# Two message-passing layers on one core: the sum of product and gathered rows goes to PSUM in place of the gather slot

## The edit

For even tiles VectorE writes the sum of product and rows back to the product's PSUM bank, and relu and low part read it there. So the gather into an even slot waits for the addition in place of the low part, and the product into an even bank waits for the low part of the tile that held the bank, four tiles back, in place of its addition. (`whole` is never true of an even tile.)

```diff
@@ gather
                 if t >= RAW and odd(t):
                     pool.wait_ge(placed[L], (t - RAW) // 2 + 1)
                 elif t >= RAW:
-                    pool.wait_ge(low[L], lows(L, t - RAW + 1))
+                    pool.wait_ge(added[L], (t - RAW) // 2 + 1)
@@ edge_product
                 if odd(t):
 
                     pe.wait_ge(placed[L], i + 1)
-                else:
-
-                    wait(pe, added[L], i - ADD_BANKS + 1)
+                elif i >= ADD_BANKS:
+
+                    pe.wait_ge(low[L], lows(L, t - 2 * ADD_BANKS + 1))
@@ message_high
-                nc.scalar.activation(to[:, t % MSG, :], edge_bank(t) if odd(t) else rows_of(L, t),
+                nc.scalar.activation(to[:, t % MSG, :], edge_bank(t),
                                      ACT.Relu).then_inc(relued[L], 1)
@@ low_message
-                nc.vector.scalar_tensor_tensor(msg_lo[L][:, t % MSG, :], edge_bank(t) if odd(t) else rows_of(L, t), 0.0,
+                nc.vector.scalar_tensor_tensor(msg_lo[L][:, t % MSG, :], edge_bank(t), 0.0,
                                                msg_hi[L][:, t % MSG, :].bitcast(F32), ALU.max,
                                                ALU.subtract).then_inc(low[L], 1)
@@ add_product
-                nc.vector.tensor_tensor(rows_of(L, t), edge_bank(t), rows_of(L, t),
+                nc.vector.tensor_tensor(edge_bank(t), edge_bank(t), rows_of(L, t),
                                         ALU.add).then_inc(added[L], 1)
```

## The computation

```python
edge_index = jnp.stack([src, dst])
# layer 0
msg = relu(x[src] + edge_attr_64 @ W_e + b_e)
aggr = segment_sum(msg, dst)                      # then (1 + eps) * x + aggr, two products with batch norm and silu
x = layernorm(x + layer0)
# layer 1
m = relu(concat([h[src], edge_attr_128]) @ W1.T + b1) @ W2.T + b2
agg = segment_sum(m, dst)                         # then a GRU cell and batch norm
x = layernorm(x + layer1)
```

## Baseline

| | |
|---|---|
| median of 3 runs | 958.14 us (948.03 to 958.62) |
| the profiled execution | 949.24 us, span 947.6 us, mean granted clock 0.925 |
| PE busy | 821.5 us (87%) |
| DVE busy | 636.5 us (67%) |
| ACT busy | 451.5 us (48%) |
| POOL busy | 367.4 us (39%) |

### Profiler output for the unedited kernel

How to read it: one execution, slowest core, us unless ns; L and a number is a source line. 1 busy time by engine, 2 the same in 40 slices (tenths; PEclk the granted TensorE clock), 3 DMA queues, 4 the chain that set the end, 5 groups by cost and what they waited for, 6 DMA issues and landing times.

```text
span 947.6 us, 11419 instructions
## 1 busy us (share of the span) xinstructions
PE 821.5 (87%) x3734; PEld 657.0 (69%) x3734; DVE 636.5 (67%) x1126; ACT 451.5 (48%) x809; POOL 367.4 (39%) x381
## 2 busy tenths in 40 slices
PE   5988777886899999796598888888889999999996
PEld 4655455654569999684376666666667789898995
DVE  5877777776798945486398677877778536354345
ACT  2877767775775413211376555655655321111122
POOL 6666656665610000124666656556562000000001
PEclk9998988888899999898889798989889999999998
DMA  8988757776740040015767656667562111010011
GB/s 223 311 265 250 229 178 210 211 216 194 211 135 1 1 178 1 1 56 164 211 193 249 203 181 202 196 190 215 171 211 68 35 67 67 1 67 0 1 45 64
DMA packets 49389, 134.38 MB, mean 142 GB/s; under 512 B 8265, under 2 KB 8521, under 8 KB 48944
## 3 DMA queue, kind: packets, MB, share of 16 engines
q0 software_dynamic: 26720, 87.58, 30.5%
q1 hardware_dynamic: 22116, 45.59, 15.1%
q10 hardware_dynamic: 492, 0.45, 0.2%
HBM read 128.47 MB, written 5.12 MB: 141 GB/s over the span
## 4 chain that ended last, share of the span: by engine, by line
PE 64%; DVE 19%; issue 7%; another core or an unknown queue 6%; ACT 2%; DMA 1%; DVEq 0%; POOL 0%; ACTq 0%; POOLq 0%
PE banks L518 34%; PE banks L545 14%; DVE msg_lo L1114 6%; PE banks L575 5%; DVE raw L1122 5%; PE banks L576 5%; PE banks L573 2%; DVE hot L1108 2%; PE banks L598 1%; DVE attr_hl L1037 1%; DVE attr_lo L1037 1%; DVE agg L1137 1%; PE banks L589 1%; DVE stats L1251 1%
## 5 line engine op out<-in xcount | busy, mean ns | idle before, releaser
L448 POOL DMA_INDIRECT raw<-table_dram,src_sb x167 | 171.5, 1027 | 110.5 <-DVE msg_lo L1114 56.3
L448 POOL DMA_INDIRECT raw<-in_x,src_sb x167 | 167.7, 1004 | 94.5 <-DVE msg_lo L1114 47.9
L1122 DVE TENSOR_TENSOR raw<-banks,raw 128x512 f32<-128x512 f32 x168 | 115.1, 685 | 124.3 <-remote 63.0
L897 ACT ACTIVATE msg_hi<-raw 128x512 fp32r<-128x512 f32 x168 | 105.8, 630 | 129.4 <-DVE raw L1122 100.4
L575 PE MATMUL banks<-msg_hi,hot 128*128 128x512 f32 x293 | 128.6, 439 | 41.0 <-DVE msg_lo L1114 35.6
L470 POOL TENSOR_TENSOR moments<-moments,minus_half 128x1 f32<-128x1 f32 x32 | 20.4, 636 | 309.3 <-DVE moments L1257 309.3
L576 PE MATMUL banks<-msg_lo,hot 128*128 128x512 f32 x293 | 123.2, 421 | 0.0
L1114 DVE SCALAR_TENSOR_TENSOR msg_lo<-raw,msg_hi 128x512 fp32r<-128x512 f32 x168 | 114.2, 680 | 0.0
L853 ACT ACTIVATE banks<-raw 128x512 f32<-128x512 f32 x166 | 98.7, 595 | 20.0 <-DMA raw<-table_dram,src_sb 12.9
L575 PEld LDWEIGHTS banks<-msg_hi,hot 128*128 128x128 f32 x293 | 60.3, 206 | 68.7 <-DVE msg_lo L1114 48.7
L545 PE MATMUL banks<-We_hi,attr 97*128 97x512 f32 x167 | 90.8, 544 | 6.7 <-issue 5.1
(11 more groups left out here) (170 smaller groups left out, 1751.7 us busy)
## 6 DMA issues: line engine op xcount, KB each, us to landing
attr_sb<-in_attr SPq DMA_DIRECT2D x84, 128.0 KB
attr_sb<-in_attr SPq DMA_DIRECT2D x42, 256.0 KB
Wg_raw<-in_Wg SPq DMA_DIRECT2D x3, 1536.0 KB, 6.3
raw<-in_x,src_sb POOLq DMA_INDIRECT x167
raw<-table_dram,src_sb POOLq DMA_INDIRECT x167
x_in<-in_x SPq DMA_DIRECT2D x5, 512.0 KB
rows<-in_x SPq DMA_DIRECT2D x1, 2560.0 KB, 12.1
table_dram<-table_sb SPq DMA_DIRECT2D x9, 256.0 KB, 2.0
```

Source lines behind the costliest of these rows:

```text
L448: pool.indirect_dma_start(rows_of(L, t), None, tables[L], bass.IndirectOffsetOnAxis(ap=src_sb[:, t:t + 1], axis=0)).then_inc(gathered[t % ...
L897: nc.scalar.activation(to[:, t % MSG, :], edge_bank(t) if odd(t) else rows_of(L, t), ACT.Relu).then_inc(relued[L], 1)
L1122: nc.vector.tensor_tensor(rows_of(L, t), edge_bank(t), rows_of(L, t), ALU.add).then_inc(added[L], 1)
```

## Forecast, written ahead of the run

In the second edge stage VectorE was taken to set the pace, 2.40 us a step, with TensorE nearly full. Ten of 28 windows losing 1.0 us each gave 958 + 10 = 968 us, 8 times in 10 between 946 and 992.

## Timing with the edit

Change in run time: +1.4%.

The kernel with the change takes 963.38 us (median of 10 runs, 959.23 to 970.51), the kernel before in the same rounds 951.92 us (945.01 to 958.62). The ratio is 1.0136, 95% interval 1.0093 to 1.018: 1.4% slower, some 13 us.

A forecast was written before the change was run, and what follows sets the result against it.

The forecast's parts named there:

- in steady flow this costs almost nothing: Edge stages, undisturbed steps: the even product's new wait closes a loop of 2.2 to 2.3 us, just under the 2.40.
- After a halt it does cost: After VectorE halts, TensorE's next products start 1.8 us later; counted as 10 of 28 windows with 1.0 us, 10 us.
- The halts are independent of slots: VectorE's halts of about 4 us, once in six steps, don't depend on gather slots; the earlier free slot counts zero.
- The halts are late gathers after all: Rival: two more gathers in flight shorten each of 28 halts by 1 us, 930 us; faster by over 2% had 0.12.
- 0.05 us shorter, off the path: The relu that now reads PSUM gets some 0.05 us shorter, on an engine with idle time.

## Afterwards

### Why the prediction had the direction and size, and where its reasons were wrong

The prediction was 10 us slower, on 958 us; 963.4 us were measured, 1.36% over the kernel before in the same rounds, some 13 us. One term of its sum held, two that it put at nothing did not, and these two in part cancel each other. That the total came out near is in part luck.

**The main cause.** The product of an even tile now waits for the low part of the tile four back, and TensorE loses its lead over VectorE. Each undisturbed step then lasts as long as the slower of the two in that step, where before the lead let TensorE average a long step with a short one; and behind a halt TensorE starts late, at a low clock. In the traces this costs some 18 us in each kernel that has the wait. What the change takes in the end depends on how much of it shorter halts give back. Times beyond 2.40 us a step, from one execution of each kernel:

| kernel | steps under 3.3 us | long, TensorE busy throughout at a low clock | other long steps | whole kernel, ratio |
|---|---|---|---|---|
| before | 10.5 | 10.9 | 117.8 | 1 |
| before, with the product's wait alone | 24.1 | 15.3 | 98.6 | 0.9961 (0.993 to 0.9993) |
| changed, slot held until the low part | 24.5 | 15.4 | 103.7 | 1.0066 (1.0037 to 1.0095) |
| changed | 18.3 | 20.8 | 113.4 | 1.0136 (1.0093 to 1.018) |

The first two columns together are 21.4 us without the wait and 39.4, 39.9 and 39.1 us with it. Four more traces agree. Without the wait, the kernel before has 20.6 us with gathers of half the rows and 14.9 with 10 slots; with it, the changed kernel has 40.0 with 10 slots and 43.2 with the early slot only from gather 40 on. The other long steps, mostly halts, give back 19, 14 and 4 us. So the wait alone is no loss to the whole kernel, and the change is one only because its other two parts, the sum in the bank and the slot free at the addition, take most of the gain in the halts away.

The longer steps are seen clean when about half the gathers are left out of both kernels, which removes nearly all halts: 839.9 us without the change, 858.4 us with it, and 14.9 of the 15.4 us between the additions lie in undisturbed steps (mean 2.34 to 2.44 us in the first stage, 2.53 to 2.61 in the second). The wait alone was not run without halts.

**The product's wait for the low part, "in steady flow this costs almost nothing": a step that failed.** The prediction compared the end of one low part (600.24) with the start of one product (600.38), and took a loop of 2.2 to 2.3 us as safe under 2.40. Without halts the loop closes in 2.42 us: 0.61 from the addition to the low part, 0.74 to the product, 1.07 to the next addition. The prediction named TensorE nearly full, but left it out of this sum: in every second step of the second stage it has 2.64 us of work. Two near-critical engines coupled without slack cost the maximum of the two each time, here some 0.1 us a step. The undisturbed steps grew by 7.8 us between the two kernels, where the sum had zero.

**"After a halt it does cost", where the clock is low: the term that made up the predicted 10 us, borne out by the trace.** It was 10 windows with 1.0 us each. The rows that it names show a clock of 0.74; the 0.5 stands in the next row of the same view:

```profile
626.00:628.00 2.00, 2.00 (x8) 1.71 (x8) 2.00 (x4) 2.00 (x5) 0.68 (x1) 0.50 0.00 0
```

Measured, long steps in which TensorE was busy throughout at a low clock went from 8 to 14, and from 10.9 to 20.8 us beyond 2.40: 9.9 us more. An example is the step from 651.95 to 656.11 in the changed kernel: the product behind the halt starts at 650.88, TensorE then runs without a pause at a clock of 0.60 and 0.55, and VectorE waits 1.68 us. The table of waits hides this. It puts 34.0 us on VectorE waiting for products where it had 42.9, but the wait of 1.68 us at 656.11 stands under "issue" there and its like at 636.12 under TensorE. The mean clock of the whole execution rose even so, from 0.925 to 0.946.

**"The halts are independent of slots": wrong.** With the slot held until the low part the changed kernel took 956.4 us, ratio 1.0066, and with the slot free at the addition 1.0136; the intervals just overlap. With the early slot only from gather 40 of a stage on it took 969.0 us, ratio 1.0173 (1.0124 to 1.0222), clear of 1.0066. So the earlier slot, which the prediction counted as worth zero, costs about 0.7%, or 7 us. In the traces of the first two the other long steps go from 103.7 to 113.4 us, while the first two columns together stay. The number of slots does less: with 10 in place of 14 the long steps stayed about as long in sum. Nor did the prediction have it that the late product shortens the halts, as the wait alone did (117.8 to 98.6 us).

The longest halt is at the start of the first stage. GpSimd, with more slots free, issued back to back until 29.58 us, and VectorE stood still for 10.06 us, where before it had been 5.08. The timeline of the changed kernel, first the last gathers, then the addition:

```profile
28.63 0.95 POOL L448 DMA_INDIRECT raw<-in_x,src_sb  x1 [0.30 <-issue]
32.89 0.94 POOL L448 DMA_INDIRECT raw<-in_x,src_sb  x1 [3.31 <-DVE banks L1122]
```

```profile
31.92 0.70 DVE L1122 TENSOR_TENSOR banks<-banks,raw 128x512 f32<-128x512 f32 x1 [10.06 <-remote]
```

In this one halt the DMA engines were full as well (share 1.02 to 1.05 from 24 to 30 us), so it does not tell gather instructions from traffic. And the start is not the whole of it: with the early slot only from gather 40 on, the first 12 steps were 8.5 us shorter and the kernel still took 969.0 us.

**"The halts are late gathers after all", the rival: wrong, and so was its gain.** Gathers of half the rows brought the DMA share from 0.75 to 0.51 in the first stage and gained nothing (957.9 us in one execution, for 952.8). The right part of the doubt was that halts have to do with gathers: about half as many gather instructions took away 112 us, 11.7%.

**The relu, "0.05 us shorter, off the path": right in the main.** The mean is 594 ns for all 293 of them, where the two forms took 630 and 583. If the odd ones kept their 583, the even ones went to some 602, an estimate: 0.03 us shorter. No gain came from it.

**Open.** With the slot held until the low part in both, the sum in the bank took 956.4 us and the sum in the slot 947.1 us, 1% apart. Between these two the addition is 8 ns longer (1.4 us over 168), undisturbed steps are the same, the long steps 5.2 us more in one execution of each. Why the place of the sum moves the halts was not found, nor why the early slot does.

### What to carry to other kernels

When a buffer's release is moved from one queue to another, look at who loses the lead: here slots nobody was short of came free earlier, and the two PSUM banks that kept TensorE ahead came free later. Where two engines are both close to the period, a loop that just fits under it is not free; count the maximum of the two in each step, not the mean. A table of waits by releaser does not price a mechanism; the long steps had to be sorted by clock and by whether TensorE paused. And a large idle time that repeats in every window deserves its own experiment before small terms around it are priced: leaving out about half the gathers showed in one run that some 110 us hang on them.

### What the runs showed of the hardware

Where GpSimd issues indirect gathers back to back, the other engines halt, and with about half the gathers left out nearly all halts are gone (long steps 18.3 us beyond 2.40, for 128.6). In the kernel before GpSimd issues them 1.25 us apart (0.95 us and 0.30 us idle), just slower than VectorE and TensorE use two in 2.40 us, so in undisturbed flow it never pauses. In such a row, completions of TensorE seem to reach VectorE and ScalarE late. A copy on ScalarE that needs only sums of TensorE started over 3 us after the last of them by the trace:

```profile
598.54 0.60 ACT L853 ACTIVATE banks<-raw 128x512 f32<-128x512 f32 x1
...
599.91 0.39 PE L576 MATMUL banks<-msg_lo,hot 128*128 128x512 f32 x1
...
603.89 0.60 ACT L853 ACTIVATE sums<-banks 128x512 f32<-128x512 f32 x1 [3.05 <-PE banks L576]
```

The addition at 605.42 came 4 us after its product had ended (601.28). ScalarE had copied the rows of the next gather at 598.54, so the rows of that addition were there, if gathers land in the order of their issue. Many halts end about 2 us after the last gather of the row: at 177.54, 196.45, 564.55, 584.37, 625.25 and 666.19 in the kernel before the addition starts 1.9 to 2.1 us after its end. The end of the first halt before the change, with the last gather and the addition:

```profile
20.66 0.94 POOL L448 DMA_INDIRECT raw<-in_x,src_sb  x1 [0.30 <-issue]
```

```profile
22.60 0.69 DVE L1122 TENSOR_TENSOR raw<-banks,raw 128x512 f32<-128x512 f32 x1 [5.08 <-remote]
```

GpSimd stopped at 21.60, VectorE resumed 1.0 us later; in the changed kernel 29.58 and 31.92. That the gather instructions and not their bytes are what matters is shown by two kernels: gathers of half the rows took 957.9 us for 952.8, about half the gathers 839.9 us for 951.7. By what path a gather delays a completion is not shown.

The Trainium skill, page "DMA: Bandwidth & Descriptors", section "SWDGE vs HWDGE vs iDMA", says that for such a DMA a program on GpSimd computes the descriptors and writes them to rings in SBUF. No run here shows the rings; the span on GpSimd is not the time of the data, as with half the rows it took 903 ns in place of 949. The same section says that VectorE in one of its modes locks GpSimd out of that part of SBUF. In the halts here it is the other engines that stand still while GpSimd works on. But a gather does take longer beside some work of VectorE: with about half the gathers, the median in the second stage was 1252 ns with the sums in the slots and 944 ns with the sums in the banks. Whether a lock is the reason was not tried.
